# Attention steps worked off in pairs, with three score tiles, one value bank and one filler bank, and tiles turned by transposing DMAs

**Profile.** How to read it: one execution, slowest core, us unless ns; L and a number is a source line. 1 busy time by engine, 2 the same in 40 slices (tenths; PEclk the granted TensorE clock), 3 DMA queues, 4 the chain that set the end, 5 groups by cost and what they waited for, 6 DMA issues and landing times.

```text
span 1271.2 us, 17093 instructions; the slowest of 8 cores (1262.4 to 1271.2 us)
## 1 busy us (share of the span) xinstructions
PE 1174.5 (92%) x6040; PEld 507.7 (40%) x6124; DVE 699.2 (55%) x851; ACT 540.4 (43%) x598; POOL 96.4 (8%) x134
## 2 busy tenths in 40 slices
PE   0366999999999999999999999999999999999997
PEld 0143433434434434444344333344433444444443
DVE  4543586476466564674764454484356433333388
ACT  1003666777777777777777777600000000000000
POOL 0200112000000000000000111210100110000000
PEclk9887999999999999999999999999999999999999
DMA  8896544112121121111111553353330303101023
GB/s 224 180 161 197 174 130 132 56 43 84 43 85 58 49 78 51 43 43 50 42 35 38 105 98 56 84 110 131 67 67 1 67 10 57 67 1 67 1 116 149
DMA packets 49427, 103.19 MB, mean 81 GB/s; under 512 B 18337, under 2 KB 18337, under 8 KB 49346
## 3 DMA queue, kind: packets, MB, share of 16 engines
q0 software_dynamic: 20192, 42.03, 16.7%
q1 hardware_dynamic: 29154, 60.06, 14.7%
HBM read 110.29 MB, written 16.91 MB: 100 GB/s over the span
## 4 chain that ended last, share of the span: by engine, by line
PE 82%; DVE 6%; DMA 6%; DVEq 2%; issue 2%; another core or an unknown queue 1%; SPq 0%; POOL 0%; ACT 0%; POOLq 0%; ACTq 0%
PE P L617 28%; PE P L571 21%; PE P L559 12%; PE P L480 8%; PE P L491 4%; PE P L512 4%; DMA mod<-wmod 3%; DMA wk_sb<-wk 3%; DVE facc L978 2%; PE P L523 2%; DVE xf L986 1%; DVE facc L982 1%; PE P L627 1%; DVE mod L679 1%
## 5 line engine op out<-in xcount | busy, mean ns | idle before, releaser
L430 ACT ACTIVATE PT<-P 128x1024 bf16<-128x1024 f32 x512 | 522.9, 1022 | 196.0 <-PE P L561 195.2
L571 PE MATMUL P<-PT,Vt 128*65 128x512 bf16 x1024 | 319.1, 393 | 0.6 <-DVE Vt L743 0.6
L978 DVE SCALAR_TENSOR_TENSOR facc<-P,wgate,facc 128x1024 bf16<-128x1024 f32 x112 | 143.8, 1284 | 195.9 <-PE P L617 194.3
L571 PEld LDWEIGHTS P<-PT,Vt 128*65 128x65 bf16 x1024 | 72.1, 110 | 117.1 <-issue 116.7
L617 PE MATMUL P<-wv_sb,h2T 128*128 128x512 bf16 x502 | 114.4, 383 | 0.6 <-issue 0.2
L617 PE MATMUL P<-wk_sb,h2T 128*128 128x512 bf16 x501 | 110.6, 379 | 0.6
L617 PE MATMUL P<-wo_sb,h2T 128*128 128x512 bf16 x501 | 110.3, 379 | 0.6
L559 PE MATMUL P<-Qn,Kt 64*128 64x512 bf16 x256 | 99.6, 390 | 7.3 <-DVE Kt L729 6.7
L561 PE MATMUL P<-Qx,Kt 64*128 64x512 bf16 x256 | 99.7, 390 | 0.0
L559 PE MATMUL P<-Qx,Kt 64*128 64x512 bf16 x256 | 99.0, 387 | 0.4
L561 PE MATMUL P<-Qn,Kt 64*128 64x512 bf16 x256 | 99.0, 387 | 0.0
(11 more groups left out here) (131 smaller groups left out, 969.3 us busy)
## 6 DMA issues: line engine op xcount, KB each, us to landing
mod<-wmod POOLq DMA_DIRECT2D x32, 512.0 KB, 4.7
xin<-x SPq DMA_DIRECT2D x16, 512.0 KB, 6.3
mod<-wmod SPq DMA_DIRECT2D x16, 512.0 KB, 11.3
xr<-x SPq DMA_DIRECT2D x16, 512.0 KB, 3.5
rbc<-recips SPq DMA_DIRECT2D x32, 256.0 KB, 4.0
xnew<-xr SPq DMA_DIRECT2D x16, 512.0 KB, 4.9
wq_sb<-ew POOLq DMA_DIRECT2D x16, 256.0 KB, 5.6
wk_sb<-ew POOLq DMA_DIRECT2D x16, 256.0 KB, 5.0
```

The costliest lines, as they stand in the source:

```text
L430: q.activation(PT[n % 3][:, :], S[n % 2][:, :], AF.Exp, bias=-3.0, scale=0.125).then_inc(sem["exp_done"])
L571: mm = q.matmul(cols(PV, c % 2, 512)[0:65, :], v4[:, h % 4, 2 * p + i, :], cols(PT[n % 3], i, 512), start=(p == 0 and i == 0), stop=(p == ...
L978: q.scalar_tensor_tensor(acc, ps[:, :], w, acc, ALU.mult, ALU.add).then_inc(sem["job_free"])
```

**Starting point.**

- median of 3 runs: 1276.79 us (1274.8 to 1283.95)
- profiled execution, its own time: 1272.86 us
- its span on the slowest core (core 2): 1271.2 us
- spans of the eight cores: 1262.4 to 1271.2 us
- busy: TensorE matmul / weight load: 1174.5 us (92%) / 507.7 us (40%)
- busy: VectorE / ScalarE / GpSimd: 699.2 us (55%) / 540.4 us (43%) / 96.4 us (8%)
- chain that ended last: PE 82%, DVE 6%, DMA 6%

**Reference program.**

```python
x = L0_attn_x                                  # (8, 2048, 1024)
mod = (silu(L0_c) @ L0_wmod).reshape(8, 6, 1, -1)
sa, ca, ga, sb, cb, gb = (mod[:, k] for k in range(6))
ga, gb = (2 * (g >= 0) - 1) * maximum(abs(g), 0.25)   # each of the two
h = layernorm(x) * (1 + ca) + sa
# 16 heads of 64; Q, K, V are (B, S, E) reshaped flat to (B * 16, S, 64)
Q, K, V = h @ wq + bq, h @ wk + bk, h @ wv + bv
attn = softmax(Q @ K.T / 8)
out = (attn @ V).reshape(B, S, E) @ wo + bo
x = x + ga * (layernorm(out + h) * gamma + beta)
h = layernorm(x) * (1 + cb) + sb
p = softmax(h @ gate_w + gate_b)               # 8 experts
w = p * (p >= 0.1);  w = w / sum(w)
x = x + gb * sum_e w[:, e] * (h @ expert_w[e] + expert_b[e])   # dense, all 8
```

**Modification.** Two steps make one block: TensorE waits once for the exponentials of both steps, then issues the scores of two later steps, then the values of both, then the filler. For that the score tiles become three and the exponentials' tiles four; the values get one bank instead of two, and the fillers one instead of two. The fillers are laid out by whole blocks, with two blocks for most units. The transposes T (but for the first pair) and H leave TensorE: SyncE's queue turns `hb` into `hT` and `h2` into `h2T` by transposing DMAs. The gate products of tiles 0 to 11 become one unit in head 14; three instead of six tiles of expert 0 are done in the heads, the other three afterwards. The column loads of `c`, `bq`, `bk` move to ScalarE's queue, the weight loads start after 9 instead of 12 modulation steps, `wo` is loaded behind three of the following `wmod` rows, and the 24 modulation sums of heads 0 and 1 start at step 9.

```diff
-EARLY = ((0, 1, 4), (5, 8, 9))
+EARLY = (0, 1, 4)
+GATED = 12
...
         if h == 0:
-            u += [("V", 0, 2), ("V", 0, 3), ("T", 1, 0), ("T", 1, 1)]
+            u += [("V", 0, 2), ("V", 0, 3)]
...
-    if h >= 14:
-        u += [("E", t, j) for t in EARLY[h - 14] for j in range(2)]
+    if h == 14:
+        u += [("G", 0, 0)]
+    if h == 15:
+        u += [("E", t, j) for t in EARLY for j in range(2)]
...
     if h >= 1:
         u += [("O", h - 1, 0)]
-    if h >= 2:
-        u += [("H", h - 2, 0)]
-    if h >= 1:
         u += [("O", h - 1, 1)]
-    if h >= 2:
-        u += [("G", h - 2, 0)]
-    if h % 2 == 1 and g < LAST:
-        u += [("T", g + 1, 0), ("T", g + 1, 1)]
     return u
...
+SIZE = {"T": (8, 1), "Q": (16, 2), "K": (16, 2), "V": (8, 2), "O": (9, 2), "B": (8, 2), "M": (1, 1),
+        "E": (8, 2), "G": (NFC * GATED, 5)}      # matmuls, blocks
+BLOCKS = STEPS // 2
...
+        some = units_of(h)
+        wide = [SIZE[u[0]][1] for u in some]
+        for k in range(len(some)):
+            if sum(wide) > BLOCKS and wide[k] == 2:
+                wide[k] = 1
+        m = BLOCKS * h
+        for u, w in zip(some, wide):
+            if h == 14 and u[0] == "O":
+                m = max(m, BLOCKS * h + 10)
+            n = SIZE[u[0]][0]
+            for k in range(w):
+                quota[m + k] += n * (k + 1) // w - n * k // w
+            m += w
+            ends.append(m - 1)
...
-    PT = [sb("PT%d" % k, [128, DM], BF16) for k in range(3)]
+    PT = [sb("PT%d" % k, [128, DM], BF16) for k in range(4)]
...
-    S, PV, MISC = P[0:2], P[2], P[3]
+    S, PV, MISC = P[0:3], P[3][:, 0:512], P[3][:, 512:1024]
...
     def sync(q):
-        q.dma_start(ccol[:, :], c_h.ap().rearrange("a (f p) -> p (f a)", p=128),
-                    allow_slow_non_contiguous=True).then_inc(sem["c_in"], 16)
...
-            if k == 5:
-                q.dma_start(bqcol[:, :], ...)       # and bkcol: both now in scalar(q)
...
+        turn_tiles(q, 1)
         for h in range(NT):
             if h > 0:
                 recip_trip(q, 2 * h - 1)
             if h >= 2:
                 residual_trip(q, h - 2)
+            if h % 2 == 1 and h // 2 + 2 <= LAST:
+                turn_tiles(q, h // 2 + 2)
             recip_trip(q, 2 * h)
...
+    def turn_tiles(q, g):
+        q.wait_ge(sem["unit_done"], UNIT[("V", g - 1, 3)] + 1)
+        for i in range(2):
+            q.wait_ge(sem["hb_done"], 2 * g + i + 1)
+            q.dma_start_transpose(hT4[:, :, i, :], hb[(2 * g + i) % 6][:, :]
+                                  ).then_inc(sem["hT_in"], 16)
...
     def residual_trip(q, t):
...
         q.wait_ge(sem["h2_done"], t + 1)
+        q.dma_start_transpose(h2T4[:, t, :, :], h2[:, :]).then_inc(sem["h2T_in"], 16)
...
     def gpsimd(q):
...
-        q.wait_ge(sem["acc_step"], 12)
+        q.wait_ge(sem["acc_step"], 9)
...
-        load_w(q, 3, wo_h)
         for k in range(16, 40):
+            if k == 19:
+                load_w(q, 3, wo_h)
             q.wait_ge(sem["acc_step"], k - 2)
...
     def scalar(q):
...
         for n in range(NSTEP):
-            q.wait_ge(sem["score"], n + 1)
-            q.activation(PT[n % 3][:, :], S[n % 2][:, :], AF.Exp, bias=-3.0, scale=0.125
+            if n % 2 == 0 and n >= 4:
+                q.wait_ge(sem["values"], n // 2 - 1)
+            else:
+                q.wait_ge(sem["score"], n + 1)
+            q.activation(PT[n % 4][:, :], S[n % 3][:, :], AF.Exp, bias=-3.0, scale=0.125
...
     def unit(q, u):
-        if k >= 2:
-            q.wait_ge(sem["unit_free"], k - 1)
+        if k >= 1:
+            q.wait_ge(sem["unit_free"], k)
...
     def values(q, n):
-        if p == 0 and c >= 2:
-            q.wait_ge(sem["chunk_free"], c - 1)
+        if p == 0 and c >= 1:
+            q.wait_ge(sem["chunk_free"], c)
...
         for h in range(NT):
             filler = units(q, units_of(h))
-            for s in range(STEPS):
-                n = STEPS * h + s
-                q.wait_ge(sem["exp_done"], n + 1)
-                if n + 2 < NSTEP:
-                    scores(q, n + 2)
-                values(q, n)
-                for _ in range(QUOTA[n]):
+            for m in range(BLOCKS * h, BLOCKS * (h + 1)):
+                q.wait_ge(sem["exp_done"], 2 * m + 2)
+                for n in (2 * m + 3, 2 * m + 4):
+                    if n < NSTEP:
+                        scores(q, n)
+                values(q, 2 * m)
+                values(q, 2 * m + 1)
+                for _ in range(QUOTA[m]):
                     next(filler)
...
     def vector(q):
...
-            while done < len(ORDER) and ENDS[done] < n:
+            if n > 0 and s % 8 == 0:
+                take_chunk(q, n // 8 - 1)
+            while done < len(ORDER) and 2 * ENDS[done] + 1 < n:
                 evac(q, ORDER[done])
                 done += 1
-            if n > 0 and s % 8 == 0:
-                take_chunk(q, n // 8 - 1)
-            if h < 2 and s % 8 in (2, 3, 6):
+            if h < 2 and s % 2 == 1 and (s >= 9 or h == 1) and k < 40:
                 accumulate(q, k)
```

More of the change, by code:

```diff
@@ L36 @@
     "x_in0", "x_in1", "xr_in0", "xr_in1", "xn_out0", "xn_out1",
-    "sum_in", "recip_out", "recip_in", "xf_in0", "xf_in1", "xf_in2", "out",
+    "sum_in", "recip_out", "recip_in", "hT_in", "h2T_in", "xf_in0", "xf_in1", "xf_in2", "out",
     "const_done", "ident_done", "silu_done", "acc_step", "gamga_done",
-    "unit_done", "unit_free", "qx_done", "score", "exp_done", "chunk_done", "chunk_free",
+    "unit_done", "unit_free", "qx_done", "score", "values", "exp_done", "chunk_done", "chunk_free",
     "recip_done", "ctx_done", "ln1_stat", "ln1_rstd", "hb_done", "ln2_stat", "ln2_rstd",
@@ L87 @@
 UNIT = {u: k for k, u in enumerate(ORDER)}
-COST = {"T": (64, 8), "Q": (112, 16), "K": (112, 16), "V": (215, 8), "O": (215, 9),
-        "H": (64, 8), "G": (60, 8), "B": (215, 8), "M": (860, 1), "E": (215, 8)}
+SIZE = {"T": (8, 1), "Q": (16, 2), "K": (16, 2), "V": (8, 2), "O": (9, 2), "B": (8, 2), "M": (1, 1),
+        "E": (8, 2), "G": (NFC * GATED, 5)}
+BLOCKS = STEPS // 2
 def pace():
-    quota, ends = [0] * NSTEP, [-1] * len(FIRST)
+    quota, ends = [0] * (NSTEP // 2), [-1] * len(FIRST)
     for h in range(NT):
[L98 to L108, removed]
+        some = units_of(h)
[12 more added lines that the diff above has]
+            ends.append(m - 1)
     return quota, ends
 QUOTA, ENDS = pace()
-JOBS = ([("E", 0, 2), ("E", 0, 3), ("E", 0, 6), ("O", 0, 15), ("E", 0, 7), ("E", 0, 10),
-         ("H", 0, 14), ("E", 0, 11), ("G", 0, 14), ("E", 1, 0), ("E", 1, 1), ("E", 1, 2),
-         ("H", 0, 15), ("E", 1, 3), ("G", 0, 15)] + [("E", 1, t) for t in range(4, 8)]
+JOBS = ([("E", 0, 2), ("E", 0, 3), ("E", 0, 5), ("O", 0, 15), ("G", 0, 12), ("E", 0, 6),
+         ("G", 0, 13), ("E", 0, 7), ("E", 0, 8), ("E", 0, 9), ("G", 0, 14), ("E", 0, 10),
+         ("E", 0, 11), ("E", 1, 0), ("E", 1, 1), ("G", 0, 15)] + [("E", 1, t) for t in range(2, 8)]
         + [("E", 0, t) for t in range(12, 16)] + [("E", 1, t) for t in range(8, 16)]
@@ L236, in build_program @@
     hT4 = hT[:, :].rearrange("p (f i t) -> p f i t", f=NFC, i=2)
+    h2T4 = h2T[:, :].rearrange("p (t f s) -> p t f s", t=NT, f=NFC)
     wp3 = wpad[:, :].rearrange("p (t c) -> p t c", t=NT)
@@ L240, in cols @@
         return t[:, n * k:n * (k + 1)]
[L242 to L246, removed]
+    bank16 = MISC.bitcast(BF16)
     def gates(t, lo, n):
@@ L420, in scalar @@
     def scalar(q):
+        q.dma_start(ccol[:, :], c_h.ap().rearrange("a (f p) -> p (f a)", p=128),
+                    allow_slow_non_contiguous=True).then_inc(sem["c_in"], 16)
+        q.dma_start(bqcol[:, :], bq_h.ap().rearrange("a (f p) -> p (f a)", p=128),
+                    allow_slow_non_contiguous=True).then_inc(sem["bqk_in"], 16)
+        q.dma_start(bkcol[:, :], bk_h.ap().rearrange("a (f p) -> p (f a)", p=128),
+                    allow_slow_non_contiguous=True).then_inc(sem["bqk_in"], 16)
         q.wait_ge(sem["c_in"], 16)
@@ L440, in scalar @@
                 rsqrt(q, 0, 2).then_inc(sem["ln1_rstd"])
[L441 to L444, removed]
+            if h == 14 and s == 16:
+                gate_exp(q, 0, 0, GATED)
         for t in (NT - 2, NT - 1):
@@ L449, in scalar @@
             rsqrt(q, 3, 1).then_inc(sem["ln3_rstd"])
-        gate_exp(q, 2, 12, 4)
+        gate_exp(q, 1, GATED, NT - GATED)
     def unit(q, u):
@@ L456, in unit @@
         k = UNIT[u]
-        if k >= 2:
-            q.wait_ge(sem["unit_free"], k - 1)
+        if k >= 1:
+            q.wait_ge(sem["unit_free"], k)
         if kind == "M":
             q.wait_ge(sem["acc_step"], 8 * (g + 1))
-            q.matmul(bank(k), ones[:, :], cols(MOD[ACC[g]], j, 512), start=True, stop=True
+            q.matmul(MISC, ones[:, :], cols(MOD[ACC[g]], j, 512), start=True, stop=True
                      ).then_inc(sem["unit_done"])
@@ L474, in unit @@
             if j == 0:
-                q.wait_ge(sem["unit_free"], UNIT[("T", g, 1)] + 1)
```

(72 more changed lines are left out.)

19 lines of the change are left out of this document (6 added, 13 removed).

**Effect.** The edit cost 0.73% of the run time.

| | before | changed |
|---|---|---|
| median | 1274.15 us (20 runs, lowest 1270.0) | 1284.61 us (20 runs, lowest 1276.77) |
| ratio | 1 | 1.0073, 95% interval 1.0053 to 1.0094 |
| profiled execution, its own time | 1272.86 us | 1280.04 us |
| its span on the slowest core | 1271.2 us | 1278.5 us |
| TensorE matmul busy | 1174.5 us (92%) | 1126.3 us (88%) |

What follows compares the result with a forecast made beforehand. The prediction took TensorE to bound the heads; savings of 84 us less losses of 52 us gave 32 us less, about 1245 us against 1277, leaned down to 1240 us, with a range of 1198 to 1270 us.

Steps and rivals of the forecast that it cites:

- the stall in the odd heads: Heads 1, 3, ... 11: VectorE waits for late row sums before the chunk freeing the value bank; 5 us each, 30 us lost.
- the wait for the first turned tiles: The first tiles turned by transposing DMAs were to cost 3 us.
- 256 blocks save about 0.23 us each, 60 us: TensorE in the heads: two steps per block need each switch between kinds of work once, saving 60 us in all.
- the passages: TensorE's switches from scores to values and from filler to scores; about 0.23 us in each step, once per block when paired.
- 28 times 1,024 columns of transposes, 12 us: Transposes taken off TensorE were to save about 0.43 us each, 12 us in all.
- With the sums started later and wo behind I take 12 us: Head 0: most of TensorE's 9.84 us wait on VectorE goes; with earlier loads too, 12 us saved.
- The feared way to slower: Transposing DMAs take some 10 us each, sums queue behind, six stalls exceed 20 us: about 1330 us; chance of slower 0.15.
- Single banks 1 us a head, head 14 5 us: Single banks behind long VectorE chains lose 14 us in all; head 14's blocks without filler, bound by ScalarE, lose 5 us.

**Why the prediction was wrong.**

I forecast 32 to 37 us less; it became 0.7%, or 9 us, more.

**Main cause.** In heads 1, 3, ... 11 SyncE's queue holds the row sums of the middle chunk behind two tile DMAs, which themselves wait for the last projection unit; VectorE waits for the sums ahead of the copy that frees the only value bank, and TensorE stands. With plain DMAs in the place of the transposing ones (the tiles then stay unturned), moving the sums ahead of the tiles, and nothing else, took the kernel from 1279.3 to 1243.4 us, from 1.002 to 0.974 of the kernel before. Copying the chunk ahead of the wait for the sums, with the sums as late as ever, gave 0.980. The swap was not measured with the transposing DMAs themselves; with the plain ones in their place, and the order as it was, the stall was nearly the same (14.0 to 14.5 us for a third chunk, against 14.9 to 15.1). One line's place in a queue thus decides between a clear gain and none.

**The steps that failed.** The forecast had this stall in its sum, but three steps were off: the stall in the odd heads was put at 30 us and cost up to 43; the wait for the first turned tiles was put at 3 us and cost 14; and what the new layout does to head 1 was in no term and cost some 13 us.

Point by point:

- *"256 blocks save about 0.23 us each, 60 us."* Right for the passages. A block took 2.39 us against 2.61 us for two steps. In a kernel with pairs, single banks and all tiles turned by TensorE, taking the steps singly again brought the step back to 1.31 us and made the kernel 97 us slower: 59 us are the passages, and the other 38 us I read as more waits for the single banks, which no run separates.
- *"28 times 1,024 columns of transposes, 12 us."* Even heads, which lose one transposed tile each, became 2.9 us shorter, where 16 blocks at 0.23 us and one transpose at 0.43 us, less the 1 us for single banks, give 3.1 us. Near enough. The paired kernel with all tiles turned by TensorE took 1271.1 us, 28 us more than the one with plain tile DMAs and the sums first, with pauses of up to 3.6 us behind VectorE: there the transposes cost far more than their 0.43 us.
- *"In odd heads 5 us of stall each, 30 us."* The mechanism was right, down to the step and the order of the queue, but it was sized too small. The pause in head 3 was 5.25 us, as forecast; but behind it TensorE ran at the lower clock (granted 0.50 for 6 us, 0.87 over the two chunks), which made 21.35 us of work that takes 18.39 us at full clock, and the forecast had no term for that. An odd head took 7.4 us more than the even one beside it on average (heads 3 to 9). The swap was worth 36 us; from the changed kernel's ratio of 1.0073 to the 0.9737 behind the swap it is 43 us, of which about 7 go to the transposing DMAs being transposing ones, not all of them in the odd heads.
- *"With the sums started later and wo behind I take 12 us; the first turned tiles 3 us."* The first was about right but could not be seen: with the first pair of tiles turned by TensorE, head 0 ended at 146.2 us, 18 us before the old kernel's, some 4 of them the pairs'. The second was the gravest error in proportion: TensorE waited 13.45 us for those tiles, and turning them on TensorE, in the kernel with plain DMAs and the sums first, was worth 14 us. The only landing that the forecast went by is one of 1.9 us from a quiet stretch, while these tiles leave at a moment in which the DMA engines were busy in the kernel before, too (a mean share of 0.98 from 95 to 106 us).
- *Head 1*, beyond its share of the stall, was in no term. It became 14.9 us longer, and was still 9 us longer with the sums ahead of the tiles. The timeline of the changed kernel shows TensorE waiting 5.79 us for a copy that stands behind a layer-norm operation of 6.05 us in VectorE, which takes 1.28 us elsewhere; the sums of modulation rows at every second step fill VectorE around it, and the granted clock over the head was 0.86, against 1.00 before. No run took this apart, and its cause stays open.
- *The feared way to slower*, transposing DMAs of 10 us each and six stalls of over 20 us, did not come: in the odd heads each took 1.23 us to issue. Only in head 0 did two take 10.26 us together.
- *"Single banks 1 us a head, head 14 5 us."* With the sums ahead of the tiles the chunk copies held TensorE for 13.4 us from 220 to 780 us, 1 us a head. Heads 14, 15 and the tail became 2 us longer together in the changed kernel, where the passages saved (32 blocks, 7 us), less the 5 us, should have made them about 2 us shorter; some 4 us more were lost there than forecast, and no run says where.

The sum of the misses: up to 13 us for the odd heads' stall, 11 us for the first tiles, some 13 us for head 1 (a saving of 4 us due, 9 us lost), 4 us for the last heads and the tail, against 41 us between forecast sum and result. These are estimates from different kernels, so that they add up so well is in part chance. The forecast's range ended at 1270 us because the pauses were priced at full clock, the first tiles as if the DMA engines were idle, and head 1 not at all.

**What to carry to other kernels.**

When banks are cut from two to one, walk through the order of the engine that empties them: every wait in it that another queue can delay can now become a wait of TensorE, so what frees a bank should stand ahead of what waits for a round trip. A queue that works in order should send what is asked for next before it waits for something else; putting the row sums ahead of two tile DMAs was worth 2.8% here. And price a pause of TensorE with the slower clock behind it, and a DMA by the traffic of the moment it is issued in.

**What the runs showed of the hardware.**

- A transposing DMA of 256 KB from SBUF to SBUF occupied SyncE's queue for 1.23 us, the plain one of the same size for 0.65 us; both landed after 2.8 us (medians). While 2 MB of `wo` and 1 MB of `x` were loading, two transposing ones took 10.26 us to issue and 10.2 and 13.8 us to land, two plain ones 7.5 us and up to 16.6 us.
- A pause of 5.25 us on TensorE was followed by matmuls at half speed: the four on the values started 1.68 us before the next ones, where it is 0.89 us at full clock. The next four on the values, 4.5 us later, were still slow (1.73 us with their overlap, against 1.05), and only those at 302.3 us, 6 us behind the pause's end, ran at full clock. The granted clock was 0.50 in between and 1.00 after.
- An operation of VectorE of 1.28 us took 6.05 us in head 1, on the five cores looked at of the changed kernel and in each of the six runs, while GpSimd ran two operations beside it. The timeline of the changed kernel (times on GpSimd are rough in these profiles):

```profile
187.31 6.05 DVE L794 SCALAR_TENSOR_TENSOR hb<-u,rstd,SAb 128x1024 bf16<-128x1024 f32 x1
187.47 2.14 POOL L397 TENSOR_TENSOR xr<-xr,BETGA 128x1024 f32<-128x1024 f32 x1
...
190.14 2.13 POOL L397 TENSOR_TENSOR xr<-xr,BETGA 128x1024 f32<-128x1024 f32 x1
```

  The Trainium skill, page "SBUF — State Buffer", section "SBUF: two separate sides", says that an operation of VectorE with two inputs in SBUF and one of GpSimd that reads SBUF exclude each other: whichever starts first holds the shared pair of ports for its whole instruction. The trace agrees in that VectorE's operation ended (193.36 us) only behind both of GpSimd's (192.27 us), as if it had waited for them. It does not agree in the order: VectorE's is shown as started 0.16 us before the first of them, in the runs too, and nearly 3 us before the second, which went ahead of it all the same.
